# A cross-attention and feed-forward kernel on 8 cores: loads merged, context parts turned by SyncE's queue, engine orders changed

## The chip, the cores and the metric

The kernel runs on the 8 cores of one Trainium2 chip. Each core takes one of the 8 sequences of the batch and computes all of it; nothing is exchanged. The time is device microseconds of the slowest core, lower is better. Every core has TensorE (PE), VectorE (DVE), ScalarE (ACT), GpSimd (POOL) and SyncE (SP), and each runs its own list of instructions in order, with semaphores between them. The order of the work is thus written out by hand, five times. The DMAs that SyncE and ScalarE issue stand in those two lists as well.

## The reference

Per sequence, `x` is 56 x 128 and `context` is 1500 x 128; 16 heads of 64, so 56 x 16 = 896 query rows.

```python
def stable_layernorm(x, g):
    x = x / jnp.max(x, axis=-1, keepdims=True)
    ...
    return (x - mean) * jax.lax.rsqrt(var + EPS) * g

x1 = stable_layernorm(layernorm(x), g_in)
q = to_heads(x1 @ Wq) * SCALE
k, v = context @ Wkv, one null key and value ahead of them
out = softmax(q @ k.T) @ v
x = x + stable_layernorm(merge_heads(out) @ Wo, g_out)
gate, up = silu(bitlinear(x, w_gate)), bitlinear(x, w_up)
return x + bitlinear(gate * up, w_down)   # activations rounded to int8 steps, weights to -1, 0, 1
```

## The kernel before

Keys and values are never formed. The queries are multiplied by the key weights instead (`key_queries`), which gives 896 rows of 128 (`qk`), and the scores are `qk` times the context; after the softmax the probabilities are multiplied by the context itself (`context_sum`), and only that 896 x 128 result meets the value weights (`values_of`) and `Wo` (`project`).

The 896 rows are 7 tiles of 128 (t = 0 to 6). A tile has 1501 score columns in 3 banks of PSUM (b = 0, 1, 2). Precision comes from splitting: `qk` and the transposed context `ctxT` are each a high and a low part, so a score bank takes three matmuls (`score_tile`, L861 to L881). Probabilities are split into two f16 halves (`halves`), and so is the context scaled to a known size (`ctx_hi`, `ctx_lo`).

One tile passes through these steps:

- TensorE `score_tile(t)` into one of two sets of three banks, so it waits for `exp` of tile t-2;
- VectorE `maxima(t)` (L606, by bank for tiles 0 to 2, else in one instruction) and `neg_max` (L617, L621);
- ScalarE `exp(t)` (L454), then `first_high_part(t)` (L463), the f16 cast of bank 0;
- VectorE `high_parts(t)` (L639), the cast of banks 1 and 2, and `last_low_part(t)` (L645), the low half of bank 2; GpSimd `low_part(t, 0)` and `low_part(t, 1)` (L376), the low halves of banks 0 and 1, in which the second waits for `high_parts(t)`;
- SyncE `transposed(t, b)` (L303 to L314): a transposing DMA per bank, in the order b = 0, 1, 2, that puts both halves into `pT` with the keys on the partitions. All 21 stand behind the loads in SyncE's list;
- TensorE `spread_sums` (L894, the inverse row sums and the null probabilities transposed; here for two tiles at a time) and `context_sum(t)` (L903 to L921, 36 matmuls, 12 per bank);
- VectorE `drain_attn(t)` (L667), which needs `copy_spread` of ScalarE (L476, L477).

`values_of` and `project` take the tiles in four groups, (0, 1), (2, 3), (4, 5), (6). The lists around them are: TensorE L968 to L999, VectorE L721 on, ScalarE L512 on, GpSimd L404 on. The two feed-forward rounding steps (`sum_weights` L672 on VectorE, `round_weights` L387 and L390 on GpSimd) are laid between.

At the start SyncE loads x, `ident_gin` (identity, gain, null key), banks 0 and 2 of `ctxT`, the context with its rows on the partitions (`ctx`), and, after that has landed, `wv`, `ffn`, `wo` (L318 to L329). ScalarE loads the three pieces of `wqk` with bank 1 of `ctxT` among them (L486, L489). The context is scaled by one number: ScalarE sums squares (L425), TensorE adds them over the partitions (L859), VectorE clamps (L589), GpSimd takes the root (L350) and scales `ctx` in three parts (L356), ScalarE casts each (L430), and VectorE subtracts (L600). `keep_warm` (L835) is filler for TensorE.

## Time and profile before

| | |
|---|---|
| median of 3 runs | 82.13 us (80.86 to 82.48) |
| the profiled execution | 81.31 us |
| its span, slowest core (core 3) | 79.8 us |
| spans of the 8 cores | 76.8 to 79.8 us |
| busy, core 3 | PE 78%, DVE 61%, POOL 43%, ACT 39% |
| HBM read | 4.56 MB |

The span runs from the first to the last instruction of a core; the profiled execution takes 1.5 us more than that. All stretches below are of core 3, in microseconds from its span's start. A busy time is an instruction's own; what a step costs the path is the distance between two starts.

### The profile page before, as it was taken

What the parts mean: (1) busy time and instruction counts of PE and PEld (TensorE: products, weight loads), DVE (VectorE), ACT (ScalarE), POOL (GpSimd) and SP (SyncE); (2) the same over time, 40 slices, a digit from 0 to 9 for tenths busy, and PEclk for the clock granted to TensorE, in tenths of its full rate; (3) what the DMA queues carried; (4) which work ended last, traced back from release to release, by engine and by line L of the source; (5) the groups of instructions that cost most, each with busy time, mean ns of one, the idle gap of its engine ahead of it and who ended that gap; (6) DMA issues with size and microseconds to landing.
All of it is one profiled execution on the core that took longest, in us unless ns stands there. A gap on an engine that the chain in (4) does not pass through costs nothing.

```text
span 79.8 us, 1810 instructions; the slowest of 8 cores (76.8 to 79.8 us)
## 1 busy us (share of the span) xinstructions
PE 62.5 (78%) x522; PEld 50.9 (64%) x522; DVE 48.9 (61%) x118; ACT 31.1 (39%) x64; POOL 34.5 (43%) x44
## 2 busy tenths in 40 slices
PE   2995799998099945993999999699998599907550
PEld 2661686987078834973988989596977466704330
DVE  0053382989799899836847898389210072784850
ACT  0420339089660790392480687704120018004010
POOL 5003066059499089095094296962189000220000
PEclk9999957999985799998888888888888888888885
DMA  0788993089899944976999958999997000000000
GB/s 0 208 183 245 295 312 124 0 278 219 353 203 98 230 82 85 180 130 123 190 29 176 186 97 156 195 185 10 206 155 148 13 8 0 0 0 0 0 0 14
DMA packets 23981, 10.21 MB, mean 128 GB/s; under 512 B 22396, under 2 KB 22820, under 8 KB 23972
## 3 DMA queue, kind: packets, MB, share of 16 engines
q1 hardware_dynamic: 23396, 8.79, 60.3%
q10 hardware_dynamic: 576, 1.31, 5.6%
q8 instruction: 4, 0.07, 0.4%
q14 instruction: 5, 0.04, 0.3%
HBM read 4.56 MB, written 0.03 MB: 58 GB/s over the span
## 4 chain that ended last, share of the span: by engine, by line
DVE 33%; PE 22%; issue 17%; DMA 8%; SPq 8%; ACT 7%; DVEq 1%; POOL 1%; ACTq 0%; POOLq 0%
DVE part_neg L606 14%; SPq L314 8%; DMA xin<-in_x 4%; ACT probs L454 4%; DMA pT<-halves 4%; DVE halves L639 3%; DVE ctx_lo L600 3%; PE scores L876 3%; PE scores L952 2%; PE attn L852 2%; PE attn L919 2%; PE scores L835 2%; PE scores L878 2%; PE scores L877 2%; PE attn L921 1%
## 5 line engine op out<-in xcount | busy, mean ns | idle before, releaser
L376 POOL TENSOR_TENSOR halves<-probs,halves 128x512 f16<-128x512 f32 x14 | 19.5, 1390 | 12.3 <-DVE halves L639 11.3
L454 ACT ACTIVATE probs<-scores,neg_max 128x1501 f32<-128x1501 f32 (+2 forms) x9 | 11.1, 1236 | 9.7 <-DVE neg_max L617 9.0
L606 DVE TENSOR_REDUCE part_neg<-scores 128x1 f32<-128x512 f32 (+2 forms) x13 | 12.8, 994 | 3.1 <-PE scores L881 1.5
L919 PE MATMUL attn<-pT,ctx_hi 128*128 128x128 f16 x60 | 11.7, 234 | 2.6 <-DVE attnT L667 1.4
L921 PE MATMUL attn<-pT,ctx_lo 128*128 128x128 f16 x60 | 11.8, 235 | 0.0
L920 PE MATMUL attn<-pT,ctx_hi 128*128 128x128 f16 x60 | 11.8, 235 | 0.0
L876 PE MATMUL scores<-ctxT_hi,qk_hi 128*128 128x512 f32 (+1 forms) x21 | 9.8, 465 | 2.5 <-DVE qk_lo L584 2.5
L835 PE MATMUL attn<-ones 128*128 128x256 bf16 x60 | 10.4, 344 | 1.5 <-DVE ones L684 1.5
L835 PEld LDWEIGHTS attn<-ones 128*128 128x128 bf16 x60 | 7.0, 122 | 4.0 <-issue 2.0
L878 PE MATMUL scores<-ctxT_hi,qk_lo 128*128 128x512 f32 (+1 forms) x21 | 8.8, 418 | 0.0
L877 PE MATMUL scores<-ctxT_lo,qk_hi 128*128 128x512 f32 (+1 forms) x21 | 8.7, 415 | 0.0
L919 PEld LDWEIGHTS attn<-pT,ctx_hi 128*128 128x128 f16 x60 | 6.4, 107 | 3.5 <-issue 3.5
...
L876 PEld LDWEIGHTS scores<-ctxT_hi,qk_hi 128*128 128x128 f32 x21 | 4.5, 213 | 3.8 <-issue 3.1
L639 DVE CAST halves<-probs 128x1024 f16<-128x1024 f32 x7 | 5.4, 778 | 2.2 <-ACT probs L454 1.3
L921 PEld LDWEIGHTS attn<-pT,ctx_lo 128*128 128x128 f16 x60 | 6.4, 106 | 0.0
L920 PEld LDWEIGHTS attn<-pT,ctx_hi 128*128 128x128 f16 x60 | 6.3, 105 | 0.0
L645 DVE TENSOR_TENSOR halves<-probs,halves 128x512 f16<-128x512 f32 x7 | 5.7, 811 | 0.6
L667 DVE SCALAR_TENSOR_TENSOR attnT<-attn,inv_ctx,spread 128x128 f32<-128x128 f32 x5 | 1.7, 343 | 6.5 <-PE attn L921 4.5
L877 PEld LDWEIGHTS scores<-ctxT_lo,qk_hi 128*128 128x128 f32 x21 | 4.6, 218 | 0.6
L878 PEld LDWEIGHTS scores<-ctxT_hi,qk_lo 128*128 128x128 f32 x21 | 4.4, 208 | 1.0
L921 PE MATMUL scores<-pT,ctx_lo 128*128 128x128 f16 x24 | 4.8, 239 | 0.0
...
## 6 DMA issues: line engine op xcount, KB each, us to landing
...
pT<-halves SPq DMA_TRANSPOSE x21, 3.3
...
```

The source lines that it names most:

```text
L314: sp.dma_start_transpose(pT[:, b, :, :, rows_of(t)].rearrange("p h c n -> p (h c) n"), halves[:, i, b, :, :].rearrange("p h n -> p (h n)") ...
L376: pool.tensor_tensor(halves[:, i, b, 1, :], probs[:, t % PROBS, b * BANK:(b + 1) * BANK], halves[:, i, b, 0, :], ALU.subtract).then_inc(lo ...
L454: nc.scalar.activation(probs[:, t % PROBS, b0 * BANK:c1], score_span(t, (b0, b1)), ACT.Exp, bias=neg_max[:, t:t + 1], accum_out=part_sum[: ...
L606: dve.tensor_reduce(part_neg[:, t, n:n + 1], score_span(t, (b0, b1)), AX.X, ALU.max, negate=True).then_inc(maxima_found, 1)
L639: dve.tensor_copy(halves[:, i, 1:, 0, :], probs[:, t % PROBS, BANK:].rearrange("p (b n) -> p b n", n=BANK)).then_inc(hi_ready, 1)
L835: nc.tensor.matmul(bank[:, 0:2 * P], warm[:, 0:P], warm, start=True, stop=True)
L876: nc.tensor.matmul(dst, qk_hi[:, rows], ctxT_hi[:, keys], start=True, stop=False)
L877: nc.tensor.matmul(dst, qk_hi[:, rows], ctxT_lo[:, keys], start=False, stop=False)
L878: last = nc.tensor.matmul(dst, qk_lo[:, rows], ctxT_hi[:, keys], start=False, stop=True)
L919: nc.tensor.matmul(dst, ctx_hi[:, c, :], pT[:, b, 0, i, rows], start=(c == 0), stop=False)
L920: nc.tensor.matmul(dst, ctx_hi[:, c, :], pT[:, b, 1, i, rows], start=False, stop=False)
L921: last = nc.tensor.matmul(dst, ctx_lo[:, c, :], pT[:, b, 0, i, rows], start=False, stop=(c == CHUNKS - 1))
```

## The change

- **Loads.** `ctxT` is one load (750 KB) on SyncE, the identity, the gain, the null key and the first three pairs of `wqk` are one load (`head`, 449 KB) at the head of ScalarE's list, and the other five pairs (`rest_wqk`, 640 KB) one behind it. `ctx` (768 KB) is not loaded any more. `wv` and `wo` follow `ctxT` at once; `ffn` is issued after the transposes of tile 0.
- **Context parts.** They are made from `ctxT`, each feature with a scale of its own, so the sum over the partitions on TensorE and VectorE's clamp go. ScalarE makes the high part (1500 columns, one instruction), VectorE the low part of bank 0, GpSimd that of banks 1 and 2 (a scaling and a subtraction each). Three transposing DMAs of SyncE (`context_moved`) turn them; they stand ahead of the 21 of the tiles, and each is as large as one of those.
- **Queries.** Pieces are 3 and 5 pairs (from 3, 3, 2), the key queries 3, 4 and 1. `queries(1)` runs ahead of the filler of score tile 0 and both later key queries directly behind that tile.
- **Low halves.** GpSimd takes banks 0 and 2 and VectorE bank 1. `exp` of tile 0 goes by bank.
- **Orders.** `spread_sums` and `copy_spread` go tile by tile, one tile ahead of each `context_sum`; `context_sum(2)` moves ahead of `score_tile(6)`; `values_of(0)` to `(2)` and `project(0)` move, `values_of(2)` to ahead of `context_sum(6)`. VectorE's drains and `sum_weights` are laid into its loop behind the maxima, `low_context` is one instruction instead of three.

```diff
-PIECES = ((0, 3), (3, 6), (6, PAIRS))
+PIECES = ((0, 3), (3, PAIRS))
+KEY_PIECES = ((0, 3), (3, 7), (7, PAIRS))
+PIECE_OF_KEY = (0, 1, 1)
...
-EXP_SPANS = (WHOLE,) * (TILES - 1) + (BY_BANK,)
+EXP_SPANS = (BY_BANK,) + (WHOLE,) * (TILES - 2) + (BY_BANK,)
+SUMMED = [t for t in range(TILES) if EXP_SPANS[t] == BY_BANK]
+
+POOL_BANKS = (0, 2)
...
+VECTOR_LOW = slice(0, BANK)
+POOL_LOW = (slice(BANK, 2 * BANK), slice(2 * BANK, M))
+
+SQUARES = (slice(0, 2 * BANK), slice(2 * BANK, M))
+CTX_MOVES = 3
+MOVE = 2 * CHUNKS // CTX_MOVES
...
-        q_bank = [bank.rearrange("p (k n) -> p k n", n=N)
-                  for bank in (scores[:, 3, 0:3 * N], side[:, 0:3 * N], side[:, 256:256 + 2 * N])]
-        squares_col = scores[:, 5, 0:1]
-        weights_col = side[:, 400:403]
-        attn_bank = [attn[:], attn[:], attn[:], scores[:, 3], attn[:], scores[:, 3], attn[:]]
+        q_bank = [scores[:, 3 + n, 0:(p1 - p0) * N].rearrange("p (k n) -> p k n", n=N)
+                  for n, (p0, p1) in enumerate(PIECES)]
+        qk_bank = (attn[:], side[:], attn[:])
+        weights_col = scores[:, 5, 0:3]
+        attn_bank = [attn[:]] * 4 + [scores[:, 3], attn[:], scores[:, 3]]
...
-                if b == BANKS - 1:
-                    sp.wait_ge(last_lo_ready, t + 1)
+                if b in POOL_BANKS:
+                    sp.wait_ge(lo_ready, len(POOL_BANKS) * t + POOL_BANKS.index(b) + 1)
                 else:
-                    sp.wait_ge(lo_ready, (BANKS - 1) * t + b + 1)
+                    sp.wait_ge(middle_lo_ready, t + 1)
...
+            def context_moved(n):
+
+                sp.wait_ge(ctx_hi_ready, 1)
+                sp.wait_ge(ctx_pads_cleared, 1)
+                if n > 0:
+                    sp.wait_ge(ctx_lo_ready, 1)
+                if n > 1:
+                    sp.wait_ge(ctx_low_pool_ready, 2)
+                part = slice(n * MOVE, (n + 1) * MOVE)
+                cols = slice(n * MOVE * P, (n + 1) * MOVE * P)
+                sp.dma_start_transpose(ctx_parts[:].rearrange("p h c d -> p (h c) d")[:, part],
+                                       ctx_halves[:].rearrange("p h n -> p (h n)")[:, cols]
+                                       ).then_inc(ctx_landed[n], 16)
+
             sp.dma_start(xin[0:N, :], a["x"]).then_inc(x_loaded, 16)
-            sp.dma_start(ident_gin[:], a["ident_gin"]).then_inc(ident_loaded, 16)
-            for k in (0, 2):
-                sp.dma_start(ctxT[:, keys_of(k)], a[f"ctxT_{k}"]).then_inc(ctxT_loaded[k], 16)
-            sp.dma_start(ctx[:], a["ctx"]).then_inc(ctx_loaded, 16)
+            sp.dma_start(ctxT[:], a["ctxT"]).then_inc(ctxT_loaded, 16)
+            sp.dma_start(wv[:], a["wv"]).then_inc(wv_loaded, 16)
+            sp.dma_start(wo[:], a["wo"]).then_inc(wo_loaded, 16)
             sp.dma_start(null_value[:], a["null_value"]).then_inc(null_value_loaded, 16)
             sp.dma_start(gout[0:N, :], a["gout"]).then_inc(gout_loaded, 16)
-
-            sp.wait_ge(ctx_loaded, 16)
-            sp.dma_start(wv[:], a["wv"]).then_inc(wv_loaded, 16)
-            sp.dma_start(ffn[:], a["ffn"]).then_inc(ffn_loaded, 16)
-            sp.dma_start(wo[:], a["wo"]).then_inc(wo_loaded, 16)
+            for n in range(CTX_MOVES):
+                context_moved(n)
...
+                if t == 0:
+                    sp.dma_start(ffn[:], a["ffn"]).then_inc(ffn_loaded, 16)
...
+                pool.wait_ge(squares_summed, 2)
+                pool.tensor_tensor(ctx_total[:], ctx_sum[:, 0:1], ctx_sum[:, 1:2], ALU.add).then_inc(squares_added, 1)
+                pool.wait_ge(squares_added, 1)
+                pool.tensor_scalar(ctx_square[:], ctx_total[:], CTX_TOP ** -2, CTX_LEAST, ALU.mult, ALU.max
...
+            def low_context(n):
+                cols = POOL_LOW[n]
                 pool.wait_ge(ctx_scale_ready, 1)
-                pool.tensor_tensor(ctx_scaled[:, part].rearrange("p c d -> p (c d)"),
-                                   ctx[:, part].rearrange("p c d -> p (c d)"),
-                                   ctx_scale[:].to_broadcast([P, BANK]), ALU.mult).then_inc(ctx_scaled_ready, 1)
+                pool.tensor_tensor(ctx_scaled[:, cols], ctxT[:, cols],
+                                   ctx_scale[:].to_broadcast([P, cols.stop - cols.start]), ALU.mult
+                                   ).then_inc(ctx_scaled_ready, 1)
+                pool.wait_ge(ctx_hi_ready, 1)
+                pool.wait_ge(ctx_scaled_ready, n + 1)
+                pool.tensor_tensor(ctx_halves[:, 1, cols], ctx_scaled[:, cols], ctx_halves[:, 0, cols], ALU.subtract
+                                   ).then_inc(ctx_low_pool_ready, 1)
...
             low_ctxT(1)
-            low_ctxT(2)
+            pool.memset(ctx_halves[:, :, M:], 0.0).then_inc(ctx_pads_cleared, 1)
             context_root()
-            scale_context(0)
-            scale_context(1)
+            for n in range(2):
+                low_context(n)
             for t in range(TILES):
-                for b in range(BANKS - 1):
+                for b in POOL_BANKS:
                     low_part(t, b)
-                if t == 0:
-                    scale_context(2)
...
+            def sum_squares(n):
+                cols = SQUARES[n]
+                act.wait_ge(ctxT_loaded, 16)
+                nc.scalar.activation(squares[:, cols], ctxT[:, cols], ACT.Square, accum_out=ctx_sum[:, n:n + 1]
+                                     ).then_inc(squares_summed, 1)
+
+            def high_context():
+                act.wait_ge(ctx_scale_ready, 1)
+                nc.scalar.activation(ctx_halves[:, 0, 0:M], ctxT[:], ACT.Copy, scale=ctx_scale[:]
+                                     ).then_inc(ctx_hi_ready, 1)
...
-            load_weights(0)
-            act.dma_start(ctxT[:, keys_of(1)], a["ctxT_1"]).then_inc(ctxT_loaded[1], 16)
-            load_weights(1)
-            load_weights(2)
+            act.dma_start(head[:], a["head"]).then_inc(head_loaded, 16)
+            act.dma_start(rest_wqk[:], a["rest_wqk"]).then_inc(rest_wqk_loaded, 16)
             act.wait_ge(constants_set, 2)
             nc.scalar.activation(scrap[:], minus_half[:], ACT.Exp)
 
             copy_queries(0)
-            high_ctxT(0)
+            sum_squares(0)
             high_queries(0)
-            high_ctxT(2)
-            sum_squares()
+            sum_squares(1)
             copy_queries(1)
+            high_context()
+            high_queries(1)
             exp(0, 0)
             first_high_part(0)
-            high_context(0)
-            high_queries(1)
-            copy_queries(2)
-            exp(1, 0)
-            first_high_part(1)
-            high_context(1)
+            exp(0, 1)
+            exp(0, 2)
             high_queries(2)
-            repeat_inverses(0)
-            high_context(2)
-            for t in range(2, TILES - 1):
+            for t in range(1, TILES - 1):
                 exp(t, 0)
                 first_high_part(t)
                 repeat_inverses(t - 1)
-                if t == 3:
-                    copy_spread(0)
-                if t == 5:
-                    copy_spread(1)
+                if t >= 2:
+                    copy_spread(t - 2)
...
+            def low_context():
+                cols = VECTOR_LOW
+                dve.wait_ge(ctx_hi_ready, 1)
+                dve.scalar_tensor_tensor(ctx_halves[:, 1, cols], ctxT[:, cols], ctx_scale[:], ctx_halves[:, 0, cols],
+                                         ALU.mult, ALU.subtract).then_inc(ctx_lo_ready, 1)
...
             copy_queries(0)
             high_ctxT(1)
+            high_ctxT(0)
+            high_ctxT(2)
             low_ctxT(0)
             low_queries(0)
+            low_ctxT(2)
+            copy_queries(1)
             maxima(0)
-            scale_squares()
-            copy_queries(1)
+            low_context()
+            low_queries(1)
             maxima(1)
             high_parts(0)
-            low_queries(1)
-            last_low_part(0)
+            middle_low_part(0)
+            sum_rows(0)
             invert_sums(0)
-            copy_queries(2)
-            low_context(0)
-            maxima(2)
-            high_parts(1)
-            last_low_part(1)
-            invert_sums(1)
             low_queries(2)
-            low_context(1)
-            low_context(2)
             invert_scale()
-            for t in range(2, TILES):
-                if t == 3:
-                    drain_attn(0)
-                if t == 4:
-                    drain_attn(1)
-                if t < TILES - 1:
+            for t in (1, 2):
+                maxima(t + 1)
+                high_parts(t)
+                middle_low_part(t)
+                invert_sums(t)
+            drain_attn(0)
+            for t in range(3, TILES - 1):
+                high_parts(t)
+                if t < TILES - 2:
                     maxima(t + 1)
-                if t == TILES - 1:
-                    drain_attn(2)
-                high_parts(t)
-                last_low_part(t)
-                if t == TILES - 1:
-                    sum_rows(t)
+                middle_low_part(t)
                 invert_sums(t)
-            drain_attn(3)
-            for k in range(3):
-                sum_weights(k)
+                if t == TILES - 2:
+                    maxima(t + 1)
+                drain_attn(t - 2)
+                sum_weights(t - 3)
+            high_parts(TILES - 1)
+            middle_low_part(TILES - 1)
+            sum_rows(TILES - 1)
+            invert_sums(TILES - 1)
             drain_attn(4)
             weight_scales()
             drain_attn(5)
...
             def queries(n):
                 p0, p1 = PIECES[n]
-                pe.wait_ge(wqk_loaded[n], 16)
+                if n > 0:
+                    pe.wait_ge(rest_wqk_loaded, 16)
                 for p in range(p0, p1):
-                    last = nc.tensor.matmul(q_bank[n][:, p - p0, :], wqk[:, p, 0, :], xnT[:], start=True, stop=True)
+                    last = nc.tensor.matmul(q_bank[n][:, p - p0, :], pair_weights(p, 0), xnT[:], start=True, stop=True)
                 last.then_inc(q_filled, 1)
 
             def key_queries(n):
-                p0, p1 = PIECES[n]
-                pe.wait_ge(q_ready, n + 1)
-                pe.wait_ge(vector_q_ready, n + 1)
-                if n > 0:
-
-                    pe.wait_ge(qk_lo_ready, n)
+                p0, p1 = KEY_PIECES[n]
+                pe.wait_ge(q_ready, PIECE_OF_KEY[n] + 1)
+                pe.wait_ge(vector_q_ready, PIECE_OF_KEY[n] + 1)
+                if n == 2:
+
+                    pe.wait_ge(qk_lo_ready, 1)
                 for p in range(p0, p1):
-                    last = nc.tensor.matmul(attn[:, (p - p0) * 2 * N:(p - p0 + 1) * 2 * N], wqk[:, p, 1, :],
+                    last = nc.tensor.matmul(qk_bank[n][:, (p - p0) * 2 * N:(p - p0 + 1) * 2 * N], pair_weights(p, 1),
                                             q[:, p].rearrange("p e n -> p (e n)"), start=True, stop=True)
                 last.then_inc(qk_filled, 1)
...
+                        if t == 0 and c == 0:
+                            pe.wait_ge(ctx_landed[0], 16)
+                            pe.wait_ge(ctx_landed[1], 16)
+                        if t == 0 and c == CB:
+                            pe.wait_ge(ctx_landed[2], 16)
...
+                    pe.wait_ge(weights_mean, 1)
...
             key_queries(0)
+            queries(1)
             keep_warm(WARM_K, scores[:, 2])
             score_tile(0)
-            square_total()
-            queries(1)
+            key_queries(1)
+            key_queries(2)
             score_tile(1)
-            key_queries(1)
-            queries(2)
             score_tile(2)
-            key_queries(2)
             score_tile(3)
             spread_sums(0)
             context_sum(0)
             score_tile(4)
+            spread_sums(1)
             context_sum(1)
             score_tile(5)
-            spread_sums(1)
+            spread_sums(2)
+            context_sum(2)
             score_tile(6)
-            context_sum(2)
+            spread_sums(3)
+            context_sum(3)
+            spread_sums(4)
+            context_sum(4)
             values_of(0)
-            context_sum(3)
-            spread_sums(2)
-            context_sum(4)
-            values_of(1)
             weight_total()
             context_sum(5)
-            spread_sums(3)
+            spread_sums(5)
+            values_of(1)
             project(0)
+            values_of(2)
+            spread_sums(6)
             context_sum(6)
-            values_of(2)
             project(1)
             values_of(3)
             project(2)
```

## Rows read from the trace of the kernel before

**Rows 1.** The spans and mean granted TensorE clocks of two cores.

```profile
core 3: 79.8 us, clock 0.846
core 5: 79.3 us, clock 0.955
```

**Rows 2.** The chain that ended last, 44 to 66 us: start, length, what.

```profile
52.59 3.00 SPq L314
...
59.51 3.05 DMA pT<-halves
```

**Rows 3.** Timeline of SyncE's queue: start, length; three of 21 transposing DMAs.

```profile
36.92 1.24 SPq L314 DMA_TRANSPOSE pT<-halves  x1
38.31 1.27 SPq L314 DMA_TRANSPOSE pT<-halves  x1
...
47.04 1.22 SPq L314 DMA_TRANSPOSE pT<-halves  x1
```

**Rows 4.** Timeline of VectorE; in brackets its idle time before and the releaser.

```profile
24.85 1.29 DVE L606 TENSOR_REDUCE part_neg<-scores 128x1 f32<-128x512 f32 x2
...
29.12 1.89 DVE L600 TENSOR_TENSOR ctx_lo<-ctx_scaled,ctx_hi 128x512 f16<-128x512 f32 x2
...
31.00 1.70 DVE L606 TENSOR_REDUCE part_neg<-scores 128x1 f32<-128x1501 f32 x1
...
32.98 0.69 DVE L639 CAST halves<-probs 128x1024 f16<-128x1024 f32 x1
33.77 0.69 DVE L645 TENSOR_TENSOR halves<-probs,halves 128x512 f16<-128x512 f32 x1
...
36.57 0.35 DVE L667 SCALAR_TENSOR_TENSOR attnT<-attn,inv_ctx,spread 128x128 f32<-128x128 f32 x1 [2.03 <-ACT spread L477]
...
42.32 1.72 DVE L606 TENSOR_REDUCE part_neg<-scores 128x1 f32<-128x1501 f32 x1 [1.54 <-PE scores L881]
```

**Rows 5.** Timeline of VectorE, TensorE and GpSimd, 8 to 16 us.

```profile
9.53 0.43 DVE L566 CAST ctxT_hi<-ctxT 128x512 fp32r<-128x512 f32 x1
...
10.10 1.27 POOL L363 TENSOR_TENSOR ctxT_lo<-ctxT,ctxT_hi 128x512 fp32r<-128x512 f32 x1 [3.27 <-DVE ctxT_hi L566]
10.26 1.66 DVE L571 TENSOR_TENSOR ctxT_lo<-ctxT,ctxT_hi 128x512 fp32r<-128x512 f32 x1 [0.31 <-ACT ctxT_hi L420]
...
12.60 0.71 PE L876 MATMUL scores<-ctxT_hi,qk_hi 128*128 128x512 f32 x1
...
13.90 1.38 DVE L606 TENSOR_REDUCE part_neg<-scores 128x1 f32<-128x512 f32 x2 [1.44 <-PE scores L878]
...
15.33 0.85 PE L841 MATMUL side<-xnT,wqk 128*128 128x56 f32 x6
```

**Rows 6.** Windows: stretch, its length, engines' busy time, PEclk, DMA share, GB/s.

```profile
0.00:8.00 8.00, 5.52 (x26) 3.52 (x26) 1.84 (x8) 1.49 (x2) 1.77 (x9) 1.00 0.61 160
8.00:13.00 5.00, 4.44 (x22) 3.48 (x23) 2.93 (x4) 2.53 (x5) 1.81 (x2) 0.67 0.91 287
...
35.60:63.60 28.00, 24.61 (x285) 21.73 (x283) 15.94 (x30) 11.16 (x28) 15.51 (x19) 0.81 0.91 133
```

**Rows 7.** Timeline of GpSimd: scaled context, then a low half beside VectorE's.

```profile
17.45 2.04 POOL L356 TENSOR_TENSOR ctx_scaled<-ctx,ctx_scale 128x512 f32<-128x512 f32 x2
...
28.19 1.66 POOL L376 TENSOR_TENSOR halves<-probs,halves 128x512 f16<-128x512 f32 x1 [2.22 <-DVE halves L639]
```

**Rows 8.** Timeline of TensorE: a context sum and a score tile, then the end.

```profile
37.18 0.22 PE L919 MATMUL attn<-pT,ctx_hi 128*128 128x128 f16 x1 [1.42 <-DVE attnT L667]
...
39.50 0.53 PE L876 MATMUL scores<-ctxT_hi,qk_hi 128*128 128x512 f32 x1
...
42.07 0.34 PE L894 MATMUL side<-ident_gin,inv_rows 128*128 128x128 f32 x1
...
63.57 0.46 PE L937 MATMUL scores<-null_row,null_value 1*64 1x112 f32 x4
...
64.27 0.70 PE L952 MATMUL scores<-wo,values 128*56 128x128 f32 x4
```

183 lines of the change are left out of this document (74 added, 109 removed).

## The prediction

> **What bounds the kernel now.** I read the cores' clocks, the chain that ended last, and then the queue or engine that each wait in it names. All eight spans lie within 3 us, and core 5 is nearly as long as core 3 at a clock of 0.955 against 0.846 [rows 1]: before the change, TensorE's speed does not set the time. Core 3 ends on a chain that leaves the engines at 52.6 us: a transposing DMA that takes SyncE 3.00 us to issue, two more, and the last one's 3.05 us of flight to 62.56 [rows 2]. Undisturbed, SyncE issues one each 1.39 us (36.92 to 38.31), and from 47.04 on (bank 1 of tile 4) it issues eight with hardly a pause [rows 3]. So the end of attention waits for SyncE's queue, because the last tiles arrive faster than the queue takes them, after having arrived too slowly. VectorE tells why [rows 4]: maxima of tile 2 at 24.85, of tile 3 only at 31.00, of tile 5 at 42.32. Between lie context work of 1.89 us, 2.03 us in which it waits for ScalarE's copied sums, and 1.54 us for TensorE's scores. From the last context sum on, everything is one serial chain.
>
> **The start.** Both queues bring 160 GB/s in the first 8 us and 287 GB/s after [rows 6]: 1.28 MB, then 0.287 MB each us. SyncE must bring x and `ctxT`, 0.80 MB. With equal shares that is 1.6 MB in all, 9.1 us; if ScalarE's 1.16 MB came first, 10.4 us. I take 9.5, the time at which the first VectorE cast of `ctxT` ran before. VectorE then makes three casts of 0.43 us, the low part of bank 0 (at most 1.66, beside GpSimd's) and the first low query part: about 12.5 [rows 5]. This is covered: TensorE went from the first key queries over the filler into score tile 0 at 12.60 without a gap [rows 5], and now five matmuls of `queries(1)` stand in between, 5/6 of 0.85 us [rows 5], up to twice that at the lower clock level of 1.2 GHz (the mean in this stretch is 0.67 [rows 6]). Bounds 0.7 and 1.4; I take 0.9, as filler goes out at the higher level later. Score tile 0 starts at 13.5, its maxima at 14.8 instead of 13.90. The head is no cost: identity and weights are needed together soon after.
>
> The row of the low part shows 1.66 us beside GpSimd's 1.27 and 0.69 for the same form at 33.77 [rows 4, 5]: the two engines exclude each other. The Trainium skill (SBUF — State Buffer, "SBUF: two separate sides") says that VectorE and GpSimd share a port pair as an exclusive lock, and that casts of VectorE in a two-port mode take it too. By that rule GpSimd's 1.27 us stands ahead of the third cast as well, and score tile 0 is ready at 13.2 instead of 12.5. That is still under TensorE's 13.5, so the sum stays and the cover shrinks to 0.3.
>
> **VectorE to tile 3.** From maxima(0) it makes: maxima 2.6 (three banks and the small steps), low context 1.0 (one 512-column subtraction of two; bounds 0.7 and 1.9), low queries 0.65, maxima(1) 2.5, casts 0.8, low half 0.7 (0.69 alone, 1.66 beside GpSimd [rows 4, 5]), small steps 0.6. That is 8.9, so maxima(2) start at 23.7, not 24.85. In these 8.9 the inputs come in time: ScalarE has the squares summed at 12.5 and GpSimd the root at 13.6, so the high context, put at 1.5 (the 1500 columns at GpSimd's and VectorE's rate or better), is there by 15.2; the key queries come directly behind score tile 0. Then maxima(2) 2.5, casts 0.8, low 0.7, inverse 0.15: maxima(3) at 27.9, 3.1 us before 31.00 [rows 4]; the two subtractions of 1.89 and a wait are gone. Up to here the gain is work and a wait that are gone.
>
> **The queue.** The three context moves are new on SyncE. The first goes at 15.3, the second behind VectorE's low part (18.3), the third behind GpSimd's second (two scalings of 1.02 and two subtractions like the 1.66 one [rows 7] from 13.6 on: 18.6), so at 19.7. Behind them waits tile 0, whose bank 0 is ready at 20: it goes at 21.1. Bank 2, GpSimd's, is ready at 23.8, goes at 24.2 and lands 3.3 us later (3.05 in rows 2): 27.5. The three moves (4.2 us of queue) are covered by 2.8 us that SyncE had to wait anyway; bound below nothing, above 4.2. `ffn` follows tile 0 and is wanted ten us later.
>
> **The loop.** A tile now costs VectorE 1.9 maxima, 0.8, 0.7, 0.1, 0.35 drain [rows 4] and 0.65 for a third of the weight sums (512 columns, as half of the 1.29 at 24.85), 4.5 us; the queue 3 x 1.39 = 4.2. TensorE costs 2.32 for a context sum and 2.57 for a score tile (the distances in rows 8) and 0.3 for the transposed sums, 5.2 at the 0.81 that core 3 was granted from 35.6 on [rows 6]. So TensorE becomes the bound. From 27.5 it has 7 x 2.32 = 16.2, 3 x 2.57 = 7.7, 6 x 0.3 = 1.8, and 3.5 for three value steps (0.7 is `values_of(2)`, 63.57 to 64.27 [rows 8], one with more heads is put at 1.1, an estimate), one projection at 0.70 [rows 8] and 0.2 for the weight total: 29.2 us, to 56.7. I add 1.0 for waits that I can't place, between nothing and the 3.57 us of VectorE's two waits. The last context sum ends at 57.7, where it ended at 63.57: 5.9 us saved. The last tile's own transposes would land at about 54.5 and not bind. Last, `values_of(2)` no longer stands behind it, 0.7 us [rows 8]. Nothing after `project(3)` changes, and the weight rounding on GpSimd still ends before.
>
> Sum: 81.31 - 5.9 - 0.7 = 74.7. The median of the runs before lies 0.8 above that execution; I add half and predict 75.1.
>
> **The rivals.**
> - *Better, 0.07.* At the full clock TensorE's 29.2 shrink to 23.7, and the queue's 54.5 plus a third of a sum end it at 55.1: 8.5 + 0.7 saved, 72.5 in the same terms.
> - *The queue stays the bound, 0.20.* VectorE gains its 3.1 us, but tiles 4 to 6 again reach SyncE closely, with one issue of 3.00 among them [rows 2]. For it: 24 transposing DMAs instead of 21, each at least 1.39. Against it: tiles 4.5 apart. 3.1 + 0.7 saved, 77.9.
> - *New waits in the loop, 0.12.* Drains stand behind maxima in VectorE's list and need a context sum, copies on ScalarE need TensorE's transposes; if tiles 3 to 6 come 5.8 us apart, as tiles 3 and 4 did (31.00, then behind the drain of 36.57 [rows 4]), and the start is 0.6 later, the maxima of tile 6 stand where they stood. Only 0.7 is saved, and 81.0 is measured.
> - *Slower, 0.09: the turned context blocks the queue.* It is in order, and its third move waits for four GpSimd instructions. The end follows tile 0's transposes one for one; 6.6 us are in hand, so from an issue at 27.7 instead of 21.1 on the change loses. It takes issues of 3.00 us for the moves and GpSimd held off by VectorE at 1.66 per step [rows 2, 5]. At 30 the time is 84.
>
> **How the numbers follow.** The forecast holds 0.52, with a range of its own from 73.5 to 76.8 (the 1.0 of waits between its bounds, the start by 0.5). About 2% (1.6 us) can be told from no change here. Faster are forecast, better and queue: 0.79; within 2% the new waits: 0.12; slower 0.09. For 8 in 10 the range takes the better case and the queue case in and leaves the last two out: 72.2 to 79.8.
>
> **What would show it.** Right: score tile 0 near 13.5; maxima(2) and (3) near 23.7 and 27.9; first tile transpose near 21; VectorE's wait for `spread` gone; TensorE with hardly any idle from 28 to 56, its context sums waiting neither for SyncE nor for drains; the chain from 35 on mostly TensorE at 0.81. Wrong: a chain that runs over SyncE's issues again at the end (queue case), idle of VectorE before maxima(4) to (6) that ScalarE's copies or TensorE end (new waits), or a `context_sum(0)` after 34 (slower). If a clock of 1.0 holds on the slowest core and the end is still at 57, my account of TensorE as the bound is wrong although the time is right.

## The result and the profile after

| | before | after |
|---|---|---|
| median, us | 81.75 (80.86 to 82.48, 4 runs) | 85.51 (84.44 to 87.02, 4 runs) |
| ratio after / before | | 1.043, 95% interval 1.026 to 1.061 |
| profiled execution, us | 81.31 | 84.44 |
| its span, slowest core | 79.8 (core 3) | 82.9 (core 1) |

The change makes the kernel slower by some 4%; forecast was 75.1. Some executions run in a slower state of the chip, with a lower clock on some cores; the ratios leave them out as far as they can be told apart, while the medians and ranges hold all runs. The spans and mean granted clocks of three cores after (before in [rows 1]):

```profile
core 1: 82.9 us, clock 0.859
core 2: 76.5 us, clock 0.941
...
core 4: 82.1 us, clock 0.824
```

The cores now lie 6.4 us apart, where before all eight lay within 3 us, and the long ones have the lower clock. The core to look at is 1. Its chain that ended last (start, length, what), as in [rows 2]:

```profile
1.49 11.20 DMA rest_wqk<-in_rest_wqk
12.82 2.35 PE scores L848 x10
15.18 1.28 PE scores L841 x6
...
21.52 0.76 DVE ctx_halves L609
22.35 1.22 SPq L343
...
25.18 3.17 SPq L329
...
31.20 0.57 SPq L360
31.92 1.22 SPq L329
33.29 4.09 SPq L329
37.53 1.22 SPq L329
...
50.41 1.23 SPq L329
...
51.83 7.02 DMA pT<-halves
```

Three stretches follow each other: the second query weights to 12.7, the start of TensorE and VectorE to 22, then SyncE without a break from 22.4 to 51.7: moves (L343), tile transposes (L329), `ffn` (L360). The last row is a landing that takes 7.02 us instead of some 3.3; no load of the program is in flight then (more on this in the last section). The view of one source line, the 21 tile transposes, says it in two rows (durations in ns of one; below, us from issue to landing):

```profile
L329 SPq DMA_TRANSPOSE pT<-halves x21: 1215/1247/4093, 25.2 to 61.3; - x21
...
DMA to landing us min/median/max: 3.1/3.5/7.4
```

The waits of SyncE's queue show no wait in the loop. Only two are left apart from the one for the result, both for the context's parts:

```profile
SPq L335 <- ACT ctx_halves L458: 13.4, 1, 13.4
SPq L338 <- DVE ctx_halves L609: 3.6, 1, 3.6
```

The start, in the timelines of TensorE and VectorE (compare [rows 5]):

```profile
12.82 2.35 PE L848 MATMUL scores<-xnT,rest_wqk 128*128 128x56 f32 x10 [3.53 <-DMA rest_wqk<-in_rest_wqk]
...
16.11 0.78 PE L879 MATMUL scores<-ctxT_hi,qk_hi 128*128 128x512 f32 x1
...
10.68 2.24 DVE L581 CAST ctxT_hi<-ctxT 128x512 fp32r<-128x512 f32 x3 [2.49 <-DMA ctxT<-in_ctxT]
...
17.85 0.69 DVE L615 TENSOR_REDUCE part_neg<-scores 128x1 f32<-128x512 f32 x1 [2.11 <-PE scores L881]
```

And VectorE in the loop (compare [rows 4]): the casts of tiles 3 to 6, and the drain that waits 3.46 us for a context sum whose transposes had not landed:

```profile
35.99 0.82 DVE L648 CAST halves<-probs 128x1024 f16<-128x1024 f32 x1 [0.43 <-ACT probs L483]
...
43.15 0.35 DVE L674 SCALAR_TENSOR_TENSOR attnT<-attn,inv_ctx,spread 128x128 f32<-128x128 f32 x1 [3.46 <-PE attn L928]
...
44.01 0.69 DVE L648 CAST halves<-probs 128x1024 f16<-128x1024 f32 x1
...
49.45 0.69 DVE L648 CAST halves<-probs 128x1024 f16<-128x1024 f32 x1 [0.54 <-ACT probs L483]
...
57.19 0.69 DVE L648 CAST halves<-probs 128x1024 f16<-128x1024 f32 x1 [2.39 <-ACT probs L483]
```

TensorE waits for the landings themselves, ahead of the context sums of tiles 1 and 5:

```profile
39.12 0.27 PE L926 MATMUL attn<-pT,ctx_parts 128*128 128x128 f16 x1 [2.46 <-DMA pT<-halves]
...
58.99 0.22 PE L926 MATMUL attn<-pT,ctx_parts 128*128 128x128 f16 x1 [3.24 <-DMA pT<-halves]
```

TensorE in windows of the same core (stretch, length, busy times, granted clock, DMA share, GB/s). In the first it is busy 4.32 us of 7, and in the second the clock is 0.50, which is the level of 1.2 GHz; it falls again at the end, 0.76 in the mean of the last.

```profile
32.00:39.00 7.00, 4.32 (x41) 3.54 (x39) 6.23 (x10) 4.10 (x11) 5.98 (x7) 0.99 0.91 188
39.00:42.00 3.00, 2.64 (x24) 2.44 (x25) 0.69 (x2) 2.48 (x4) 0.74 (x3) 0.50 1.33 228
42.00:59.00 17.00, 13.50 (x166) 12.16 (x164) 11.71 (x20) 6.71 (x19) 6.96 (x8) 0.99 1.17 151
59.00:66.00 7.00, 6.80 (x79) 5.60 (x80) 0.95 (x5) 1.21 (x5) 4.73 (x8) 0.76 0.76 155
```

One core can be a special case, so I took six events from the trace of every core. Each number is the median over the eight cores of the time at which the event starts; the columns are score tile 0, VectorE's casts of tiles 0, 3, 4 and 6, and the last context matmul of TensorE (of line L919 before, L926 after). The last column counts the cores on which the granted clock fell to 0.50 between 45 us and that matmul. The kernels of the experiments stand in the same table; each row is one execution, and they are of several chips.

| us | score 0 | cast 0 | cast 3 | cast 4 | cast 6 | last context matmul | cores with a fall |
|---|---|---|---|---|---|---|---|
| before | 12.8 | 20.9 | 39.1 | 44.2 | 51.0 | 62.8 | 0 |
| after | 15.9 | 24.9 | 35.5 | 42.7 | 56.3 | 65.2 | 7 |
| e1_ffn_early | 15.0 | 24.8 | 35.4 | 40.2 | 52.6 | 62.6 | 7 |
| e1_again | 15.0 | 24.2 | 34.7 | 39.5 | 52.0 | 60.3 | 4 |
| e8_again | 14.6 | 23.9 | 34.5 | 39.3 | 51.7 | 60.4 | 0 |
| a2_start_only | 14.1 | 23.5 | 33.7 | 39.7 | 53.2 | 62.6 | 8 |
| e7_start_of_before | 13.0 | 22.5 | 32.8 | 37.9 | 50.3 | 59.8 | 5 |
| e11_best_again | 13.3 | 22.9 | 33.1 | 38.8 | 49.5 | 60.2 | 0 |
| b3_values_ahead | 12.0 | 20.5 | 38.8 | 43.4 | 50.3 | 61.8 | 0 |
| b4_values_filler | 11.7 | 20.0 | 38.2 | 43.0 | 49.8 | 63.2 | 0 |
| e2_wv_behind_rest | 14.4 | 24.2 | 34.8 | 42.3 | 56.0 | 66.7 | 5 |
| e3_queries_behind_score | 15.0 | 27.4 | 37.9 | 44.8 | 58.1 | 69.7 | 8 |
| e4_no_ctx_moves | 16.3 | 25.5 | 36.1 | 43.4 | 56.9 | 64.7 | 2 |
| b1_ffn_among | 12.5 | 21.4 | 39.6 | 44.4 | 51.2 | 62.2 | 0 |
| e8_filler_in_waits | 15.1 | 24.0 | 34.6 | 39.4 | 51.8 | 61.1 | 1 |
| a0_changed | 15.2 | 24.6 | 35.2 | 43.1 | 56.7 | 66.8 | 6 |
| a1_filler_only | 14.9 | 24.3 | 34.9 | 41.6 | 54.8 | 64.6 | 0 |
| a3_maxima_only | 15.2 | 24.2 | 34.8 | 41.8 | 54.2 | 63.7 | 4 |
| e9_all_mended | 13.1 | 22.7 | 33.0 | 38.5 | 51.0 | 60.5 | 1 |
| e10_maxima_first | 13.5 | 22.7 | 33.0 | 38.2 | 49.3 | 60.7 | 0 |

Read the first two lines from left to right. The change starts 3 to 4 us late, has made that good and 3.6 us more by tile 3, and then takes 20.8 us from the cast of tile 3 to that of tile 6, where it took 11.9. The expected gain was there at 35 us; it went after that.

### The profile page after: what moved, and what is told of

Read it like the earlier page. It is cut to its first block, busy times and chain, and to the rows that moved or that the text cites. A ratio compares the mean times of both kernels' runs of the same rounds, so it can differ in the third digit from the quotient of the medians.

```text
span 82.9 us, 1825 instructions; the slowest of 8 cores (76.5 to 82.9 us)
## 1 busy us (share of the span) xinstructions
PE 62.2 (75%) x520; PEld 50.8 (61%) x520; DVE 48.0 (58%) x118; ACT 31.0 (37%) x71; POOL 33.9 (41%) x47
## 4 chain that ended last, share of the span: by engine, by line
SPq 33%; DMA 22%; PE 22%; DVE 10%; issue 8%; ACT 1%; ACTq 1%; DVEq 0%
SPq L329 29%; DMA rest_wqk<-in_rest_wqk 14%; DMA pT<-halves 8%; SPq L343 3%; PE scores L848 3%; PE scores L960 2%; DVE part_neg L615 2%; PE attn L926 2%; PE scores L841 2%; PE scores L949 2%; PE attn L928 1%; PE scores L944 1%; PE attn L927 1%; PE scores L880 1%; PE scores L879 1%
## 5 line engine op out<-in xcount | busy, mean ns | idle before, releaser
L411 POOL TENSOR_TENSOR halves<-probs,halves 128x512 f16<-128x512 f32 x14 | 18.2, 1307 | 16.7 <-ACT halves L492 8.8
L926 PE MATMUL attn<-pT,ctx_parts 128*128 128x128 f16 x60 | 13.4, 251 | 6.3 <-DMA pT<-halves 6.3
L483 ACT ACTIVATE probs<-scores,neg_max 128x1501 f32<-128x1501 f32 (+2 forms) x11 | 11.6, 1056 | 11.2 <-DVE neg_max L626 6.8
L615 DVE TENSOR_REDUCE part_neg<-scores 128x1 f32<-128x512 f32 (+2 forms) x13 | 12.7, 989 | 3.2 <-PE scores L881 2.5
L927 PE MATMUL attn<-pT,ctx_parts 128*128 128x128 f16 x60 | 13.5, 253 | 0.0
L928 PE MATMUL attn<-pT,ctx_parts 128*128 128x128 f16 x60 | 13.4, 253 | 0.0
L926 PEld LDWEIGHTS attn<-pT,ctx_parts 128*128 128x128 f16 x60 | 6.8, 114 | 7.3 <-issue 7.2
L841 PE MATMUL attn<-ones 128*128 128x256 bf16 x60 | 9.8, 329 | 1.5 <-DVE ones L691 1.5
L928 PEld LDWEIGHTS attn<-pT,ctx_parts 128*128 128x128 f16 x60 | 7.0, 116 | 0.0
L927 PEld LDWEIGHTS attn<-pT,ctx_parts 128*128 128x128 f16 x60 | 6.9, 115 | 0.1
L373 POOL TENSOR_TENSOR rstd<-var_eps,minus_half 56x1 f32<-56x1 f32 x3 | 1.7, 553 | 11.9 <-DVE var_eps L769 7.2
L503 ACT COPY spread<-side 128x128 f32<-128x128 f32 x7 | 1.8, 262 | 9.3 <-PE side L899 9.3
L848 PE MATMUL scores<-xnT,rest_wqk 128*128 128x56 f32 x10 | 2.4, 422 | 3.5 <-DMA rest_wqk<-in_rest_wqk 3.5
```

The lines of the kernel that those rows point to most:

```text
L411: pool.tensor_tensor(halves[:, i, b, 1, :], probs[:, t % PROBS, b * BANK:(b + 1) * BANK], halves[:, i, b, 0, :], ALU.subtract).then_inc(lo ...
L483: nc.scalar.activation(probs[:, t % PROBS, b0 * BANK:c1], score_span(t, (b0, b1)), ACT.Exp, bias=neg_max[:, t:t + 1], accum_out=part_sum[: ...
L615: dve.tensor_reduce(part_neg[:, t, n:n + 1], score_span(t, (b0, b1)), AX.X, ALU.max, negate=True).then_inc(maxima_found, 1)
L841: nc.tensor.matmul(bank[:, 0:2 * P], warm[:, 0:P], warm, start=True, stop=True)
L926: nc.tensor.matmul(dst, ctx_parts[:, 0, c, :], pT[:, b, 0, i, rows], start=(c == 0), stop=False)
L927: nc.tensor.matmul(dst, ctx_parts[:, 0, c, :], pT[:, b, 1, i, rows], start=False, stop=False)
```

## The experiments

Medians in us with their range; "before" is the kernel before on the same chip, in turns with the others. The changed kernel itself ran only for the result above and as a0, so a median is set beside it across chips. A ratio is given where there is an interval for it. Where not, scatter between the runs was too large for one.

| | this | before | ratio |
|---|---|---|---|
| e1_ffn_early | 83.59 (82.73 to 85.39) | 82.60 | |
| e1_again | 83.10 (78.17 to 83.61) | 80.98 | |
| e2_wv_behind_rest | 85.38 (85.07 to 88.56) | 82.60 | |
| e3_queries_behind_score | 87.88 (86.93 to 90.86) | 82.60 | |
| e4_no_ctx_moves | 84.48 (84.27 to 86.25) | 82.60 | |
| b1_ffn_among | 81.35 (80.30 to 82.14) | 81.19 | 0.998 [0.991, 1.005] |
| b3_values_ahead | 79.91 (79.00 to 81.25) | 81.19 | 0.972 [0.958, 0.986] |
| e7_start_of_before | 80.61 (78.24 to 82.28) | 81.19 | 0.987 [0.974, 0.999] |
| e8_filler_in_waits | 80.64 (80.37 to 80.68) | 81.19 | 0.989 [0.980, 0.997] |
| e8_again | 80.86 (79.35 to 82.62) | 80.98 | 0.990 [0.984, 0.996] |
| a0_changed | 86.99 (83.56 to 87.95) | 83.06 | |
| a1_filler_only | 85.04 (83.83 to 86.19) | 83.06 | |
| e9_all_mended | 82.65 (80.23 to 83.24) | 83.06 | |
| e10_maxima_first | 80.53 (78.83 to 83.84) | 83.06 | |
| a2_start_only | 83.68 (82.89 to 84.71) | 81.03 | |
| a3_maxima_only | 85.04 (81.82 to 87.58) | 81.03 | |
| b4_values_filler | 82.32 (81.71 to 83.12) | 81.03 | 1.018 [1.013, 1.023] |
| e11_best_again | 79.92 (79.03 to 82.36) | 81.03 | 0.986 [0.978, 0.993] |

My first theory was: the late start (rest_wqk late, queries ahead of score tile 0, one cast chain) and a full queue. The rival was that the moves themselves block the queue.

**ffn out of the loop.**

```diff
+            sp.dma_start(ffn[:], a["ffn"]).then_inc(ffn_loaded, 16)
             for n in range(CTX_MOVES):
                 context_moved(n)
 ...
-                if t == 0:
-                    sp.dma_start(ffn[:], a["ffn"]).then_inc(ffn_loaded, 16)
```

> The changed kernel with the load of ffn issued ahead of the three context moves instead of between the transposing DMAs of tiles 0 and 1; nothing else. In the changed kernel's profile SyncE never waits after 22.4 us, and its issue at 33.29 takes 4.09 us with ffn in flight beside it. Theory A (the queue bounds the loop, and ffn among the transposes stalls it): the long issue goes, the last transposing DMA is issued about 3 us earlier than 61.3, and the time falls by 2.5 to 3.5 us, from 85.5 to about 82.5. Theory B (the loss is the late start alone, first score tile at 16.1 instead of 12.6): no change, within 0.7 us.

The long issue at tile 1 is gone: it was 3.06 to 4.27 us on all eight cores after, and in SyncE's timeline (core 7) the second transpose of tile 1 now reads

```profile
33.00 1.25 SPq L329 DMA_TRANSPOSE pT<-halves  x1
```

The typical core's last context matmul comes 2.6 us sooner than after (62.6), which is level with before; the median of the times is 1.9 us under 85.51, which was measured on another chip. What remains sits in single cores, and their rows led to one more possible cause, the clock. Core 7 in windows (stretch, length, busy times, granted clock, DMA share, GB/s):

```profile
44.00:52.00 8.00, 6.92 (x97) 6.04 (x95) 5.91 (x9) 4.20 (x12) 3.65 (x5) 1.00 1.23 167
52.00:60.00 8.00, 6.37 (x55) 5.51 (x56) 2.56 (x8) 2.30 (x10) 6.20 (x9) 0.54 0.78 150
60.00:66.00 6.00, 6.00 (x53) 4.98 (x51) 0.00 (x0) 0.57 (x4) 0.00 (x0) 0.50 0.01 3
```

In the last column but two the clock is 0.54 and 0.50 from 52 us on, the level of 1.2 GHz. The clock falls at 52.7, while TensorE waits for a transpose; its timeline:

```profile
53.63 0.27 PE L925 MATMUL attn<-pT,ctx_parts 128*128 128x128 f16 x1 [1.85 <-DMA pT<-halves]
53.69 0.31 PE L926 MATMUL attn<-pT,ctx_parts 128*128 128x128 f16 x1
53.80 0.31 PE L927 MATMUL attn<-pT,ctx_parts 128*128 128x128 f16 x1
53.90 0.31 PE L925 MATMUL attn<-pT,ctx_parts 128*128 128x128 f16 x1
```

One matmul each 0.11 us instead of each 0.06, just where the serial end begins.

**ffn among the tiles in the kernel before.** The converse: `ffn` moved behind tile 0's transposes in the kernel before.

> The kernel before with one line moved: ffn is issued behind the transposing DMAs of tile 0, as in the changed kernel. Theory A (an ordinary load in flight stalls transposing DMAs): one of the issues of tile 1 takes 3 to 4 us in place of 1.2 to 1.8. The queue of this kernel had waits of some 9 us in its middle, so the stall can be made good: the time rises by 0 to 2 us, not by 3. Theory B (the stall comes from something else in the changed kernel): no issue over 3 us at tile 1.

The stall comes here too (SyncE's timeline, core 1):

```profile
31.09 3.39 SPq L314 DMA_TRANSPOSE pT<-halves  x1
```

and the time does not show it: 0.998. It is a smaller stall, 1.75 to 3.42 us on the eight cores for the 3.06 to 4.27 after, and there is room for it: VectorE reaches tile 3 at 39.6 here, for 35.5 after, and the queue has time to catch up. So the same edit is free or dear according to the queue's slack. The change took the slack away with tiles that come closer; the next run says that the three more entries are not what did it.

**No moves.**

```diff
-            for n in range(CTX_MOVES):
-                context_moved(n)
```

> The changed kernel without the three context moves; the turned context is zeros from a memset on GpSimd (one instruction more, at the start), so the attention part of the output is left out and only the time is read. Theory C (the moves take 3 x 1.39 us of a queue that bounds everything): the time falls by 3 to 4 us. Theory A and B (they lie in time that SyncE had to wait for the first tile anyway; GpSimd's first low half is ready at 24.5 and the first tile's transpose was issued at 25.2): it falls by under 1 us.

84.48, some 1 us under the changed kernel, but across chips, and by the medians' distances to before (1.9 for 3.8 us) it would be 1.9. The profiled runs are closer: the typical core's last context matmul is at 64.7 for 65.2, and the first tile transpose goes at 23.9 to 24.8 on the eight cores, after the change at 23.1 to 25.5. The moves lie in time in which the queue had to wait for tile 0 anyway. So the rival "the turned context blocks the queue" does not carry the loss; its price is 0.5 us by the events and at most 1.9 by the medians.

**The start, three ways.** `wv` and `wo` wait until `rest_wqk` has landed (e2); `queries(1)` behind score tile 0 (e3); the keys in three loads on two queues with ScalarE and VectorE sharing the casts, as before, together with e1 and e2 (e7); and that start without e1 (a2).

```diff
+            sp.wait_ge(rest_wqk_loaded, 16)
             sp.dma_start(wv[:], a["wv"])
```

> The changed kernel with one wait more: SyncE issues wv and wo only when rest_wqk has landed. Theory B (rest_wqk comes late, at 11.6 to 12.8 us on the cores, because wv and wo share the DMA engines with it, and the first score tile stands behind it): rest_wqk lands near 10.5, the first score tile runs 1 to 2 us earlier, and the time falls by as much. Theory A (the queue of transposes alone sets the end): the first tile's transposes also come earlier, so a gain of 1 to 2 us would not contradict it; no gain at all would say that the queue does not start with the scores.

`rest_wqk` is there sooner on every core; core 1 as an instance (TensorE's timeline, against 12.82 after):

```profile
11.46 1.29 PE L849 MATMUL scores<-xnT,rest_wqk 128*128 128x56 f32 x10 [1.34 <-DMA rest_wqk<-in_rest_wqk]
...
14.73 0.77 PE L880 MATMUL scores<-ctxT_hi,qk_hi 128*128 128x512 f32 x1 [1.32 <-DVE qk_lo L600]
```

but now the second row waits for VectorE's chain of casts, and the time is not better (85.38): the cast of tile 3 comes 0.7 us sooner than after, the last context matmul 1.5 us later, with the clock low on five cores behind 56 us. So `rest_wqk` was late because it shared the DMA engines with `wv` and `wo`: ahead of them, TensorE could begin on it 0.3 to 2.2 us sooner on the eight cores. The Trainium skill (DMA: Bandwidth & Descriptors, "Queues, rings and completion order") says that each DMA engine takes turns between the queue rows that have work, packet by packet; by that rule a load on a second queue is slowed by everything on the first, as here.

```diff
             key_queries(0)
-            queries(1)
             keep_warm(WARM_K, scores[:, 2])
             score_tile(0)
+            queries(1)
```

> The changed kernel with queries(1) directly behind score tile 0 instead of ahead of its filler, and the two copies of those queries moved behind the high context (ScalarE) and behind the maxima of tile 0 (VectorE). Theory B: the first score tile no longer waits for rest_wqk, so it runs at 13 to 13.5 us instead of 14.7 to 16.4, the high context and the first context move come earlier, and the time falls by 2 to 3 us. If the start is hidden by a queue that is late for reasons of its own (theory A alone), it falls by under 1 us.

A miss, and slower (87.88). The typical core's score tile 0 gains 0.9 us (15.0); the second queries' copies and key queries then stand in VectorE's way: on core 4 the low query part waits 2.18 us for ScalarE's high part and the cast of tile 0 comes at 29.45 (VectorE's timeline).

```profile
24.94 0.62 DVE L599 TENSOR_TENSOR qk_lo<-side,qk_hi 128x448 fp32r<-128x448 f32 x1 [2.18 <-ACT qk_hi L471]
...
29.45 0.69 DVE L648 CAST halves<-probs 128x1024 f16<-128x1024 f32 x1
```

Moving `queries(1)` and its copies back is no remedy, at least not in this order.

```diff
-            sp.dma_start(ctxT[:], a["ctxT"]).then_inc(ctxT_loaded, 16)
+            for k in (0, 2):
+                sp.dma_start(ctxT[:, keys_of(k)], a[f"ctxT_{k}"]).then_inc(ctxT_loaded[k], 16)
 ...
+            act.dma_start(ctxT[:, keys_of(1)], a["ctxT_1"]).then_inc(ctxT_loaded[1], 16)
             act.dma_start(rest_wqk[:], a["rest_wqk"]).then_inc(rest_wqk_loaded, 16)
```

> The changed kernel with ffn issued early (as in e1), wv, wo and ffn behind the landing of rest_wqk (as in e2), and the start of the kernel before: ctxT in three loads (banks 0 and 2 on SyncE, bank 1 on ScalarE between head and rest_wqk), its casts shared by VectorE and ScalarE, both low parts of banks 1 and 2 on GpSimd. Theory: the merged load makes the first score tile wait for one landing at 10.5 us, then for three casts in a row on one engine, and then for rest_wqk. With pieces the first score tile runs at 13 to 13.5 us, the first tile's transposing DMA at 22 to 23, and with the stall gone too the time is 80 to 81.5 us. If the end is set by TensorE's clock and its waits for landings rather than by when the queue starts, it stays at 83 and above.

> The changed kernel with only its start put back (context keys in three loads, their casts on two engines, wv and wo behind the second query weights); ffn stays among tile 0's transposes, and the last tiles are as changed. If the start is the main cause: about 3 us under the changed kernel, level with the kernel before. If the queue must be free as well: score tile 0 comes 1.5 to 3 us sooner, but the 3 to 4 us issue behind ffn is still there at tile 1, and the time stays 1 to 2 us above the run that had both (80.6).

With both mended, 80.61 and 0.987 (the interval reaches 0.999). With the start alone 83.68. The table of events separates them; a2 and e7 differ in the place of `ffn` alone. The start is worth 1.4 us at the cast of tile 0 and 1.8 at that of tile 3 (after against a2). From the cast of tile 3 to that of tile 6 it takes 19.5 us with `ffn` in the loop and 17.5 without (a2, e7), 20.8 and 17.2 with the start as changed (after, e1): `ffn`'s place is worth 2.0 to 3.6 there.

**values_of(2) ahead of the last context sum**, alone, in the kernel before:

```diff
-            context_sum(6)
             values_of(2)
+            context_sum(6)
```

> The kernel before with values_of(2) ahead of context_sum(6) in TensorE's list. My term for it was 0.7 us, the time of those matmuls behind the last context sum, since TensorE waits there for the last transposing DMA anyway. Rival: it waits for the drain of tile 5 instead, and starts the last context sum later by as much, so nothing is gained.

0.972, or 1.3 us by the medians: it beats both kernels, by more than the 0.7 expected. In the profiled runs 0.83 us of it show between the last context matmul and VectorE's reading of the output (3.66 before on the typical core, 2.83 here); a further 1.0 us is there already at the last context matmul (61.8 against 62.8), and I don't explain it.

**Filler in the waits.** If the fall of the clock in the waits is a cause of its own, keeping TensorE busy in them has to gain time although it adds work. Behind 45 us the three profiled executions of after, e1 and e1_again have 18 falls, and each begins inside a wait of 1.3 to 3.2 us for a transpose or within 1.8 us of its end. Not every such wait brings one: core 6 of e1_again waited 2.09 us and kept its clock.

```diff
+                if t >= 5:
+                    keep_warm(12, attn_bank[t])
                 for b in range(BANKS):
                     pe.wait_ge(pT_landed[t % HALVES][b], 16 * landings(t))
```

> The kernel of e1 (ffn early) with 12 filler matmuls of 256 columns ahead of the context sums of tiles 5 and 6, where TensorE waited 1.85 us for a transposing DMA and its granted clock then fell to 1.2 GHz from 52.7 to 66.3 us on core 7. Theory D (that wait and the fall behind it are what ate e1's gain on the slowest cores): no fall on any core before the end of attention, time 80 to 81.5. Rival: the fall comes anyway, or the fillers (1.3 us at the full clock, each time) stand in the path: 83.5 to 85.

> The changed kernel with ffn issued ahead of the context moves, the same kernel as e1_ffn_early, now on one chip with the next one. Waits for transposes of tiles 5 and 6 and, after them, the lower clock level again on the slow cores: 83 to 84, or 1.01 to 1.03 of the kernel before.

> The same with 12 filler matmuls ahead of context sums 5 and 6. If the clock's fall is a cause of its own: about 2 to 3 us under e1_again on the same chip (80.5 to 81.5), although 24 matmuls are added. If the earlier difference lay in the chip: as in the kernel before, the fillers only cost their 24 matmuls, and it is level with or up to 2 us over e1_again.

Without filler 83.10, with it 80.86, on one chip in turns; in the first runs, on two chips, it had been 83.59 and 80.64. Core 7 with filler, same windows as above (52.00 to 60.00 had 0.54 and 55 matmuls):

```profile
52.00:60.00 8.00, 7.43 (x106) 6.16 (x103) 1.28 (x7) 1.62 (x7) 5.15 (x8) 1.00 0.55 106
```

What the filler does to the clock is shown. In e8_again no wait of TensorE over 1 us is left behind 30 us, and the cores with a fall go from 7 and 4 (e1, e1_again) to 1 and 0 (e8, e8_again), and from 6 to 0 on the changed kernel (a0, a1).

What it is worth in time is less clear. The kernel without filler is a lottery over eight cores. Its profiled execution in e1_again took 78.17 us, the shortest of any kernel here, and no core's clock was under 0.888; that in e1_ffn_early took 83.31, with two cores at 0.822:

```profile
core 3: 81.6 us, clock 0.822
...
core 7: 81.7 us, clock 0.822
```

The casts of tile 6 lie only 0.6 us apart in the two. Over all executions of the pair on one chip, 7 of 48 core spans without filler are over 80 us, and 3 of 96 with it; 6 and none have a mean clock under 0.85, and the long ones are single cores, not a whole die. The middle core span, though, is 76.0 us without filler and 77.3 with it. So the filler does not speed up the typical core, it makes it some 1 us longer; the median of the slowest core falls because the long cores become rare. The shortest execution without filler (78.17) is under every one with it (79.35 to 82.62). So the gain is one of the median over a lottery, and no gain is shown where no core is long.

**The same filler in the kernel before and in the changed kernel.**

> The kernel before with the values of group 2 ahead of the last context sum, and 12 filler matmuls ahead of the waits for the transposes of tiles 5 and 6. The first alone gave 1.3 us of median. If the fall of TensorE's clock in those waits costs this kernel too, another 1 to 2 us: 78 to 79 where the kernel before has 81 to 82. If the values sum already filled the wait, nothing more: 79.9.

1.3 us over the kernel before, where b3 without it lay 1.3 us under it (another chip): the filler costs about what it takes, two groups of 1.47 us, as in TensorE's timeline of e8 (core 7):

```profile
49.05 1.47 PE L840 MATMUL attn<-ones 128*128 128x256 bf16 x12
```

The windows say why it can't gain there: in b3 TensorE is at 1.00 from 44 us to behind the last context sum on all eight cores (core 1 below), so there was no fall to keep away.

```profile
44.00:52.00 8.00, 6.74 (x109) 6.20 (x108) 6.12 (x11) 5.79 (x15) 6.09 (x7) 1.00 0.94 174
52.00:60.00 8.00, 7.18 (x112) 6.10 (x109) 3.58 (x11) 1.89 (x7) 4.68 (x7) 1.00 1.11 151
```

> The changed kernel as it is, for a comparison on the same chip as the three beside it: 4.3% slower than before, by the first measurement (interval 2.6 to 6.1%).

> The changed kernel with the 12 filler matmuls ahead of the context sums of tiles 5 and 6 and nothing else. Theory D (TensorE's falls to 1.2 GHz behind its waits for landings are a cost of their own): 1 to 3 us faster than the changed kernel, and no fall between 50 us and the end of attention on any core. Rival (the falls cost only because the queue had come early, as in e1; here the late queue hides them): within 0.7 us of the changed kernel.

On the changed kernel itself the filler is inconclusive in time: 2 us in the medians, none between the lowest runs (83.83 and 83.56).

**VectorE's order at the end.** `maxima(6)` ahead of tile 5's middle low half:

> The changed kernel with only maxima(6) put ahead of tile 5's middle low half and inversion. The time between VectorE's casts of tiles 5 and 6 falls from 7.7 us to about 5.9. If SyncE's queue sets the end, back to back since tile 0, nothing is gained (within 0.5 us). If VectorE's order sets it, tile 6's first transpose is issued 1.5 to 1.8 us sooner and the time falls by as much.

On the changed kernel alone: 85.04 (81.82 to 87.58), nothing that can be told. The casts of tiles 5 and 6 come 5.9 us apart instead of 7.7 (49.06 and 54.99 on core 3), but the queue keeps the end: the typical core's last transposing DMA lands at 62.0 us, after the change at 62.5.

> The kernel of e7 (start in pieces, ffn early, wv and wo behind rest_wqk) with the 12 fillers of e8. If the three causes are separate, the gains of e7 and e8 add: e1 to e8 gave 3 us, e1 to e7 as much, so 77.5 to 79 us, 3 to 5% faster than before. If the fall of the clock was already part of e7's gain, 80 us.

> The kernel of e9 with the maxima of tile 6 ahead of VectorE's low half of tile 5, as for the tiles before. In the changed kernel the casts of tile 5 and tile 6 lie 7.7 us apart on every core (3.3 before), since casts, low half, maxima and exponentials of the last tile follow one another. Theory F (that serial stretch sets when the last transposing DMAs can start): they come 0.7 to 1.6 us earlier and the time falls by as much. Rival (the queue is busy through that stretch anyway, 21 issues of 1.39 from the first tile's): no change, within 0.5 us of e9.

> The run with the start, ffn, filler and maxima mended, once more with more rounds beside the others. All causes mended: 79 to 80.5, 1 to 2 us under the kernel before. If one of them is not a cause but chance of the chip: level with the kernel before, 81 to 82.

e9 and e10 are both e7 with filler and differ in VectorE's order alone. Their medians, 82.65 and 80.53 on one chip, look like a gain of 2 us, but the ranges overlap (four runs each), the middle core span is 77.0 us in both, and though the cast of tile 6 comes 1.7 us sooner, the last context matmul does not (60.5 and 60.7). So it is not shown that the order counts. All of it together gives 79.92, ratio 0.986; e7, without filler and with the late order, has 0.987. Both beat the kernel before by 1% or so, but b3, one line moved, is as good or better.

## Why the prediction was wrong

- **The start: wrong, 2.4 us on the typical core.** Measured on core 1: `ctxT` at 10.68 for 9.5, score tile 0 at 16.11 for 13.5, maxima(0) at 17.85 for 14.8. Two terms made it. The landing of `rest_wqk` was not in the sum at all; `queries(1)` could begin only at 12.82, after TensorE had waited 3.53 us. And `queries(1)` was put at 5/6 of the row of 0.85 us: that row is three pairs in six matmuls, so five pairs are ten matmuls, 1.4 us at the row's pace. It took 2.35 at the lower clock (1.29 at the upper in e2), for the 0.9 put. A third term was wrong but hidden on this core: the three casts took 2.24 us where three of 0.43 were put, and VectorE was ready at 14.1, ahead of TensorE; in e2 it is the term that binds (core 1). By the rule of the Trainium skill that I named beside the sum (SBUF — State Buffer, "SBUF: two separate sides") GpSimd's work holds up the third cast; the trace agrees with it: two casts took 0.43 us and the third 1.57, to 0.36 us behind the end of GpSimd's low part. No run tells whether it was the lock.
- **VectorE to tile 3: right.** Forecast from maxima(0) were 8.9 us to maxima(2) and 13.1 to maxima(3); core 1 took 9.6 and 13.8. Only the start is late: 27.4 and 31.6 for 23.7 and 27.9. The gain is even larger one step on: from maxima(0) to the cast of tile 3 it takes 18.1 us instead of 25.1 (13.90 in [rows 5], and 38.97 in the timeline before). The wait for the copied sums is gone.
- **The queue: wrong, the step that decides.** `ffn` was costed at nothing ("wanted ten us later"). I asked when its data are wanted and not what its transfer does to the transposes behind it: one issue of 3.06 to 4.27 us on each core. Tiles were put 4.5 us apart against 4.2 us of queue; in the trace of core 1, 23 transposes and `ffn` took from 22.4 to 61.3, 1.8 us from one transpose to the next and not 1.39. The load's place did not show in the time of the kernel before (b1) and cost 2.0 to 3.6 us here (e1; a2 against e7). The stall of 3.00 in [rows 2] was in view, and I used it only for one issue in a rival.
- **The loop: wrong in the mechanism.** TensorE was to be the bound at a constant 0.81. It waits instead for landings of up to 7.4 us (for 3.3 forecast), 6.6 us in all on core 1, and its clock is no constant: 1.00 while it has work, 0.50 in or behind a long wait, up to the last context sum. The 0.81 was real on cores 2 and 3 of the one execution that I read, and no other trace here has it on any core. I had the clock as a term of the rate; here it is for the most part a consequence of the waits.
- **VectorE at the end: missing.** The 7.7 us between the last two casts (3.2 before) were not in the sum, since I costed one tile's work and did not lay out the order of tiles 5 and 6. What it costs in time is not shown, neither alone (a3) nor behind the others (e9, e10).
- **The tail: right.** 0.7 forecast for `values_of(2)`; 3.66 to 2.83 on the typical core, 0.83.
- **The rivals.** "Slower" had the right sign and the wrong mechanism: without the moves the last context matmul comes 0.5 us sooner (e4). Of "the queue stays the bound" the mechanism was right, and the price was not: I kept VectorE's 3.1 us of gain in it, but a gain ahead of a full queue is lost in it. Its 77.9 is close to the 78.17 of e1_again by chance: that is another kernel, one execution of six, and the clock fell on four cores even there. The sign of "new waits" appeared too, VectorE's 3.46 us for a context sum, but that sum was waiting for the queue.

Not settled is how the 4 us split exactly: the causes do not add up, as each hides behind another. Together the start and the place of `ffn` account for all of it: e7 changes nothing else, and its ratio is 0.987 for 1.043. That the falls of the clock make the slowest core slower is argued from the traces, and no run removes them without adding work.
